# Paired histogram columns with a reordered start, and a third expert layer that keeps weights stationary and sums the experts in PSUM

## The diff under test

Counting: 18 chunks of 24 columns (the last padded with -1). Two edge columns go through one matmul, side by side in its stationary and its streamed operand; the two diagonal blocks of the result hold the counts, and are added after the trip through DRAM. The edges are loaded ahead of the rows, counting is interleaved with the row statistics, and the sortedness test comes after it. GpSimd's addition of a bias row to all rows of `base` becomes a DMA that first writes that row into all of `base_d` and a DMA that adds to it. The table is made ahead of the attention weights' low halves.

Layer 3: the weights are stationary and 448 nodes stream, into two PSUM banks that stay open over all eight experts. The router's weight is multiplied into the layer 2 output on VectorE ahead of its split, with the weights brought through DRAM and broadcast to 128 partitions by a DMA for each expert. The bias of all experts is one product of 24 rows, and the sum is copied out, transposed back in eight pieces, added to the residual, and stored one group later.

```diff
-CH = 25
-NCH = EC // CH
+CH = 24
+NCH = ECP // CH
...
+            sp.dma_start(edg[:, :, :], e3).then_inc(S["edges_in"], 16)
             for i in range(4):
                 sp.dma_start(x_all[:, 7 * i:7 * i + 7, :], xv[:, 7 * i:7 * i + 7, :]).then_inc(S[f"x_in{i}"], 16)
-                if i == 1:
-                    sp.dma_start(edg[:, :, :], e3).then_inc(S["edges_in"], 16)
...
+            sp.wait_ge(S["bo_hi"], 1)
+            sp.wait_ge(S["bo_lo"], 1)
+            for r, part in enumerate((0, 0, 1)):
+                sp.dma_start(bos[EXP * r:EXP * r + EXP, :].bitcast(f32), bo_h[:, part, :].bitcast(f32)).then_inc(S["bo_in"], 16)
+            sp.wait_ge(S["consts"], CONSTS)
+            for i in range(4):
+                sp.dma_start(base_d.rearrange("(t p) d -> p t d", p=P)[:, 7 * i:7 * i + 7, :],
+                             bc_out(T["brow"][:, :], 7)).then_inc(S["base_init"], 16)
             sp.wait_ge(S["cnt_sb"], 1)
-            sp.dma_start(cnt_d.rearrange("(a b) -> a b", b=CB), T["cnt_ab"][:, :]).then_inc(S["cnt_out"], 16)
-            sp.wait_ge(S["cnt_out"], 16)
-            sp.dma_start(T["cnt_t"][:, :], cnt_d.rearrange("(t p) -> t p", p=P)).then_inc(S["cnt_in"], 16)
+            for r in range(2):
+                sp.dma_start(cnt_d[r, :].rearrange("(a b) -> a b", b=CB),
+                             T["cnt_ab"][r:2 * CA:2, CB * r:CB * r + CB]).then_inc(S["cnt_out"], 16)
+            sp.wait_ge(S["cnt_out"], 32)
+            sp.dma_start(T["cnt_t"][:, :, :], cnt_d.rearrange("r (t p) -> t r p", p=P)).then_inc(S["cnt_in"], 16)
...
+            def send_weights(g, last):
+                after(sp, "l2_mul", g * EXP)
+                after(sp, "wr_used", g)
+                sp.wait_ge(S["mt_lo"], mt_count(g, W_AT - last) + 1)
+                settle(sp)
+                sp.dma_start(wt_d.rearrange("k r n -> r k n"), wT[:, :, :]).then_inc(S["wt_out"], 16)
+                sp.wait_ge(S["wt_out"], g * 16 + 16)
+            def load_weight(g, e):
+                settle(sp)
+                sp.dma_start(wb[:, e % 2, :],
+                             wt_d[0:1, TG * e:TG * e + TG, :].rearrange("k t n -> k (t n)").to_broadcast([128, GN]))\
+                    .then_inc(S[f"wb_in{e % 2}"], 16)
...
+            def group(g, prepare, ahead):
+                q, last = g + 1, int(not prepare)
+                send_weights(g, last)
+                load_weight(g, 0)
+                load_rows(g)
+                if ahead:
+                    sp.wait_ge(S["g_ps"], g * 2 + 4)
+                    load_xg(g + 2)
+                if not isinstance(g, int) or g:
+                    store(g - 1)
+                sp.wait_ge(S["wr_used"], g + 1)
+                load_weight(g, 1)
+                for e in range(EXP - 2):
+                    if prepare and e in (1, 2, 4) and (ahead or e < 4):
+                        next_base(q, e // 2)
+                    sp.wait_ge(S["l2_mul"], g * EXP + (e + 1))
+                    load_weight(g, e + 2)
+                if ahead:
+                    next_base(q, 3)
...
@@ gpsimd
             for i in range(4):
                 pool.wait_ge(S["base_mul"], 7 * i + 7)
-                q = x_all[:, 7 * i:7 * i + 7, :]
-                link(pool.tensor_tensor(q, q, bc_out(T["brow"][:, :], 7), ALU.add))
-                pool.dma_start(bv[:, 7 * i:7 * i + 7, :], q).then_inc(S["base_out"], 16)
+                pool.wait_ge(S["base_init"], 64)
+                pool.dma_start(bv[:, 7 * i:7 * i + 7, :], x_all[:, 7 * i:7 * i + 7, :], accum_op=ALU.add)\
+                    .then_inc(S["base_out"], 16)
...
@@ scalar, expert_high and the copy out
-                after(act, name + "_act", m * 2 + 2)
                 if l:
-                    after(act, "y_ps", m * TG)
+                    after(act, "l2_mul", m + 1)
+                    after(act, "l3_done", m)
+                else:
+                    after(act, name + "_act", m * 2 + 2)
...
+            def y_out(g):
+                act.wait_ge(S["l3_done"], (g + 1) * EXP)
+                if not isinstance(g, int) or g:
+                    act.wait_ge(S["mp_ps"], out_count(g - 1) + TG)
+                act.activation(ysb[:, 0, :], YP[0][:, 0:GN], ACT.Copy).then_inc(S["y_evac"], 1)
...
@@ vector, start
+            one_hots(0, 0)
+            row_stats(0)
+            one_hots(1, 1)
+            row_scales(0)
+            row_stats(1)
+            one_hots(2, 0)
...
+            dve.wait_ge(S["bo_hi"], 1)
+            dve.tensor_tensor(bo_h[:, 1, :], bo_f[:, :], bo_h[:, 0, :].bitcast(f32), ALU.subtract)\
+                .then_inc(S["bo_lo"], 1)
...
@@ vector, groups
-            def add_bias(g, t):
-                dve.wait_ge(S["mp_ps"], g * 8 + (t + 5))
-                dve.tensor_tensor(xb[:, t, :], MP, x1[:, t, :], ALU.add).then_inc(S["mp_free"], 1)
-            def add_expert(g, e):
-                for t in range(TG):
...
-                    dve.scalar_tensor_tensor(out=acc[:, t, :], in0=YP[t], scalar=wn[:, t, e:e + 1],
-                                             in1=xb[:, t, :] if e == 0 else acc[:, t, :],
-                                             op0=ALU.mult, op1=ALU.add).then_inc(S["y_used"], 1)
+            def out_add(g, t):
+                dve.wait_ge(S["mp_ps"], out_count(g) + (t + 1))
+                if t == 0:
+                    dve.wait_ge(S["held"], g + 1)
+                dve.tensor_tensor(xb[:, t, :], out_of(g, t), xb[:, t, :], ALU.add).then_inc(S["mp_free"], 1)
+            def hold(g):
+                after(dve, "out_sent", g * 16)
+                dve.tensor_copy(xb[:, :, :], x1[:, :, :]).then_inc(S["held"], 1)
+            def weigh(g, e):
+                m = g * EXP + e
+                after(dve, "l2_act", m * 2 + 2)
+                dve.wait_ge(S[f"wb_in{e % 2}"], (g * (EXP // 2) + (e // 2 + 1)) * 16)
+                dve.tensor_tensor(t2[:, :, :], t2[:, :, :], bc_out(wb[:, e % 2, :], 2), ALU.mult)\
+                    .then_inc(S["l2_mul"], 1)
...
                     cut_low("l1", g, e + 1)
+                    if e == 1:
+                        hold(g)
                     if prepare and e in (1, 2, 4):
                         residual(q, e // 2)
...
+                    weigh(g, e)
                     cut_low("l2", g, e)
                     if prepare and e in (1, 3, 5):
                         agg_cut(q, e // 2 + 1)
-                    add_expert(g, e - 1)
...
@@ tensor, count
-                for j in range(CH):
-                    ins = pe.matmul(CNT[:CA, 0:CB], oneA[:, k, :, j], oneB[:, k, :, j],
-                                    start=first and j == 0, stop=last and j == CH - 1, skip_group_check=True)
+                a2 = oneA[:, k, :, :].rearrange("p a (h j) -> p (a h) j", h=2)
+                b2 = oneB[:, k, :, :].rearrange("p b (h j) -> p h b j", h=2)
+                for j in range(CH // 2):
+                    ins = pe.matmul(CNT[:2 * CA, 0:2 * CB], a2[:, :, j], b2[:, :, :, j],
+                                    start=first and j == 0, stop=last and j == CH // 2 - 1, skip_group_check=True)
...
@@ tensor, layer3
-                for t in range(TG):
-                    w = slice(t * P, t * P + P)
-                    if e and t % 2 == 0:
-                        pe.wait_ge(S["y_used"], m * TG + (t - 2))
+                for c in range(2):
+                    w, out = slice(128 * c, 128 * c + 128), YP[c][:, 0:GN]
                     for k in range(2):
-                        pe.matmul(YP[t], h2[:, 0, k, w], whi[:, e, 2, k, :], start=k == 0, stop=False)
-                        pe.matmul(YP[t], h2[:, 0, k, w], wlo[:, e, 2, k, :], start=False, stop=False)
-                        ins = pe.matmul(YP[t], h2[:, 1, k, w], whi[:, e, 2, k, :], start=False, stop=k == 1)
-                    ins.then_inc(S["y_ps"], 1)
+                        pe.matmul(out, whi[:, e, 2, k, w], h2[:, 0, k, :], start=False, stop=False)
+                        pe.matmul(out, wlo[:, e, 2, k, w], h2[:, 0, k, :], start=False, stop=False)
+                        ins = pe.matmul(out, whi[:, e, 2, k, w], h2[:, 1, k, :], start=False,
+                                        stop=e == EXP - 1 and k == 1)
+                ins.then_inc(S["l3_done"], 1)
+            def bias(g):
+                pe.wait_ge(S["wr_in"], g * 32 + 32)
+                after(pe, "y_evac", g * 2)
+                for c in range(2):
+                    ins = pe.matmul(YP[c][:, 0:GN], bos[:, 128 * c:128 * c + 128],
+                                    wb[0:3 * EXP, 1, :].bitcast(f32r), start=True, stop=False)
+                ins.then_inc(S["wr_used"], 1)
...
-            def bias(g, t, last):
-                small_bank(mt_count(g, W_AT - last) + 1, g * 8 + (4 + t))
-                pe.matmul(MP, wT[:, :], bo4[:, t, :], start=True, stop=True).then_inc(S["mp_ps"], 1)
+            def out_transpose(g, t, last):
+                pe.wait_ge(S["y_evac"], g * 2 + 2)
...
+                for c in range(2):
```

(148 more changed lines are left out.)

118 lines of the change are left out of this document (52 added, 66 removed).

## The computation

```python
xn = layernorm(x)
deg = segment_sum(ones, dst) + 1                       # the graph part counts destinations
g  = gcn(xn @ W.T, deg, src, dst) + b                  # gather by src, sum by dst
x  = x + (a*xn + (1-a)*g) + mix(xn)                    # mix: linear attention over all nodes, then an MLP
z  = layernorm(x)
w  = softmax(z @ Wr + br)                              # 8 experts, one weight per node and expert
h  = relu(bn1(einsum("bfd,edh->bfeh", z, W1) + b1))
h  = relu(bn2(einsum("bfeh,ehk->bfek", h, W2) + b2))
y  = einsum("bfeh,ehd->bfed", h, Wo) + bo
out = x + einsum("bfed,fe->bfd", y, w)
```

## Where the time went without the edit

| quantity | value |
|---|---|
| time, median of 3 | 895.99 us |
| the profiled execution's span | 898.4 us |
| busy share PE / PEld / DVE / ACT / POOL | 89% / 81% / 58% / 50% / 58% |
| PE busy in 290 to 750 us | 460.00 of 460 us |
| PE busy in 820 to 898 us | 68.10 of 78 us |
| edge counting, first one-hot to end of the last | 25.62 to 87.37 us |
| counts back from DRAM, first VectorE instruction on them | 94.47 us |
| table halves written by VectorE | 98.56 to 111.04 us |
| weights, rows and tables written and read by DMA | 104.05 MB |
| 784 KB blocks from SBUF to DRAM, issue to landing, self_d / base_d | 7.1 / 5.1 us |

### One profiled run, no edit

One profiled execution on the slowest core, in us unless ns is written; L12 is line 12 of the kernel. 1 busy time (PEld: TensorE's weight loads), 2 busy tenths in 40 slices (PEclk: granted clock), 3 DMA queues, 4 the chain that ended last, 5 costly groups with the idle time before them and its releaser, 6 DMA issues.

```text
span 898.4 us, 15106 instructions
## 1 busy us (share of the span) xinstructions
PE 799.9 (89%) x4724; PEld 724.4 (81%) x4724; DVE 520.8 (58%) x1091; ACT 448.4 (50%) x746; POOL 518.6 (58%) x527
## 2 busy tenths in 40 slices
PE   0739199996659999999999999999999999998996
PEld 0739167775648999899989998999999998987995
DVE  4896857774474556455655555455455554554453
ACT  2820734541475645555555555555555555454552
POOL 4370467667637677767767776676777777400000
PEclk9999999997869999999999999999999999999998
DMA  9640455555854333533343334433533333200000
GB/s 231 215 143 1 122 166 169 163 159 176 269 182 124 102 105 106 151 109 105 104 144 114 104 109 137 114 102 100 155 104 109 108 109 99 81 1 22 1 1 21
DMA packets 54276, 104.05 MB, mean 116 GB/s; under 512 B 13767, under 2 KB 36839, under 8 KB 54116
## 3 DMA queue, kind: packets, MB, share of 16 engines
q0 software_dynamic: 23520, 65.17, 25.8%
q1 hardware_dynamic: 25684, 26.54, 9.9%
q10 hardware_dynamic: 5040, 11.93, 3.6%
HBM read 84.32 MB, written 19.28 MB: 115 GB/s over the span
## 4 chain that ended last, share of the span: by engine, by line
PE 82%; DVE 6%; DMA 4%; issue 3%; POOL 2%; ACT 1%; SPq 1%; DVEq 0%; POOLq 0%; ACTq 0%; PEldq 0%
PE bank L1338 11%; PE bank L1443 6%; PE bank L1444 6%; PE bank L1445 6%; PE bank L1411 5%; PE bank L1425 5%; PE bank L1412 5%; PE bank L1413 5%; PE bank L1431 5%; PE bank L1426 5%; PE bank L1261 5%; DMA x_all<-x_in 2%; PE bank L1526 2%; POOL G L418 2%; DVE oneB L779 2%
## 5 line engine op out<-in xcount | busy, mean ns | idle before, releaser
L418 POOL DMA_INDIRECT G<-table_d,idx x448 | 466.0, 1040 | 184.1 <-issue 148.0
L617 ACT ACTIVATE t<-bank,bnbi,bnsc 128x448 f32<-128x448 f32 x224 | 156.1, 722 | 160.5 <-PE bank L1431 81.8
L1069 DVE TENSOR_TENSOR h<-t,h 128x896 fp32r<-128x896 f32 x112 | 121.8, 1092 | 192.0 <-ACT h L627 192.0
L627 ACT ACTIVATE h<-t 128x896 fp32r<-128x896 f32 x112 | 105.6, 949 | 68.0 <-PE bank L1445 67.7
L1443 PE MATMUL bank<-whi,h 128*112 128x256 f32 x448 | 130.4, 291 | 3.8 <-DVE acc L1161 3.8
L1444 PE MATMUL bank<-wlo,h 128*112 128x256 f32 x448 | 129.2, 288 | 0.0
L1445 PE MATMUL bank<-whi,h 128*112 128x256 f32 x448 | 129.0, 288 | 0.0
L1338 PE MATMUL bank<-G,oh 128*112 128x512 f16 x448 | 114.8, 400 | 4.6 <-DMA G<-table_d,idx 4.6
L1338 PEld LDWEIGHTS bank<-G,oh 128*112 128x112 f16 x448 | 100.7, 283 | 8.4 <-DMA G<-table_d,idx 4.9
L1411 PE MATMUL bank<-x2T,whi 128*128 128x448 f32 x224 | 89.9, 401 | 0.9 <-DVE x2T L1101 0.9
L1161 DVE SCALAR_TENSOR_TENSOR acc<-bank,wn,acc 112x256 f32<-112x256 f32 x196 | 81.7, 476 | 10.0 <-PE bank L1445 10.0
(11 more groups left out here) (224 smaller groups left out, 1354.9 us busy)
## 6 DMA issues: line engine op xcount, KB each, us to landing
G<-table_d,idx POOLq DMA_INDIRECT x448
xnT_d<-xT ACTq DMA_DIRECT2D x28, 224.0 KB, 2.2
xg<-xnT_d SPq DMA_DIRECT2D x7, 896.0 KB, 5.3
wraw<-wffn_in ACTq DMA_DIRECT2D x7, 768.0 KB, 7.2
x_all<-x_in SPq DMA_DIRECT2D x4, 784.0 KB, 12.1
self_d<-xn SPq DMA_DIRECT2D x4, 784.0 KB, 7.1
base_d<-x_all POOLq DMA_DIRECT2D x4, 784.0 KB, 5.1
table_d<-tb POOLq DMA_DIRECT2D x14, 224.0 KB, 3.7
```

Of the source, the lines that this page charges most:

```text
L418: pool.indirect_dma_start(G[:, u, s, :], None, table_d, bass.IndirectOffsetOnAxis(ap=idx[:, k, u * US + s:u * US + s + 1], axis=0),).then_ ...
L617: act.activation(buf[:, c, :], banks[c][:, 0:GN], ACT.Relu, bias=bnbi[:, l, e, c:c + 1], scale=bnsc[:, l, e, c:c + 1]).then_inc(S[name + " ...
```

## Forecast, written ahead of the run

TensorE, busy without a gap from 290 to 750 us, was taken to bound the kernel by its matmul intervals. Savings of 17 (layer 3) + 8 (bias) - 3 (end) + 11 (start) = 33 us gave 863 us, range 840 to 884.

## On the chip

The kernel now needs 1.3% more time.

The changed kernel takes 906.69 us, the median of 5 executions (904.29 to 911.61), against 895.99 us before. The ratio is 1.0128, with an interval of 1.0096 to 1.0159. The profiled execution spans 909.8 us, where the one before spans 898.4.

The account below looks back on a forecast made before the run.

Parts of the forecast that it names:

- 22 us less: Third layer: 17 us from layer 3 and 8 from the bias, less 3 for last expert, copy out and end transposes.
- The start: Before the groups: counting ends 25 us sooner, near 62 us; 14 taken off for DMA queues, 11 kept.
- What layer 3 saves on TensorE: Layer 3 blocks: 2.79 us becomes 2.48, saving 0.31 us for each of 56 experts, 17 us.
- What the bias saves: Each group: four bias products, 2.4 us, become two products and eight transposes; 1.2 us less, 8 us over 7 groups.
- There the time is the sum of matmul intervals: From 290 to 750 us TensorE is busy without a gap, so its matmul intervals alone make the time.
- The multiplication hidden by TensorE: Between layers 2 and 3: the added 1.09 us on VectorE has over 7 us, so nearly all is hidden.
- The fear: Every layer 3 waits for the added multiplication: 61 us more, about 921 us; ending slower had chance 0.04.

## Looking back

### Why the prediction was wrong

The forecast was 863 us, faster by 33; the kernel takes 906.69 us, slower by 10.7.

The main cause is in the third layer. Put alone into the kernel before, it takes 905.2 us, 7.6 us more than that kernel, where 22 us less were forecast. TensorE does save its time there, but the groups no longer run at TensorE's pace. GpSimd's gathers, stretched by the new multiplication on VectorE, set it together with two new waits for VectorE. Five of the seven groups, from the second MLP product (the one that prepares a group) to the seventh, took 462.7 us before and take 466.3 after. With the multiplication cut to 4 of 448 nodes, and nothing else changed, they take 456.6 and the kernel 892.6 us; with a quarter of the gathers left out they take 456.0. The start, which was to give 11 us, gave none: the first MLP product comes 4.5 us later.

- **What layer 3 saves on TensorE: right.** 17 us were forecast from 0.31 us an expert. Most blocks take 2.44 to 2.56 us, where they took 2.79 to 2.93.
- **What the bias saves: right.** 1.2 us a group was forecast. Bias products and transposes back take 0.60 + 0.73 = 1.33 us a group instead of 2.44.
- **"There the time is the sum of matmul intervals": this step failed.** TensorE was busy without a gap from 290 to 750 us, and I took that for slack everywhere else. GpSimd had little: from 290 to 770 us it waited only 19 us for TensorE, about 3.6 us in a group of 92. The forecast took that much from each group, 2.5 us in layer 3 and 1.2 in the bias, and the longer gathers, 24.6 us over seven groups, took 3.5 us a group from the other side. A second engine stood just behind the first, at a distance that I never read. TensorE now waits 6.6 us for gathered rows in the five groups, and some 3 us more go by the lower clock behind two of these waits.
- **The multiplication hidden by TensorE: true in the groups, and its price came elsewhere.** The fear was that layer 3 would wait for it, 61 us in all. Layer 3 blocks wait 3.7 us in all. But the operation reads two operands from SBUF, and gathers that run beside it take longer: in all 24.6 us more, 1095 ns against 1040 in the mean. The additions that it replaced read one operand from PSUM. They had more VectorE time (81.7 us for 196 of them, against 61.2 us for the 56 multiplications), and yet the kernel with them has its gathers at 1040 ns, and the one with neither, the multiplication cut, at 1030 ns. The additions were also smaller and of another form, so that it is the place of the operands that matters is not shown apart. The Trainium skill says in "SBUF — State Buffer", section "SBUF: two separate sides", that VectorE and GpSimd share one pair of ports to SBUF, which a VectorE operation with two SBUF inputs and a GpSimd operation that reads SBUF take in turn and don't share. The trace agrees that one of the two is held up, the gathers, by 0.5 us for each 1.09 us multiplication.
- **New waits at the start of a group: not in the sum.** VectorE's three copies of the transposed weights put 1.18 us between two of TensorE's transposes, and the transposes back go through one small PSUM bank, where the last of the four waits 1.3 us for VectorE's addition of the one before. With the transposes back and the additions left out the five groups take 472.0 us instead of 466.3, since the gathers hold them; with a quarter of the gathers left out 456.0 us; with both left out 441.6 us. That is 88.3 us a group, or 89.0 with the 0.7 us of the transposes that this run lacks, and my sum of matmul intervals gave 92.5 - 2.5 - 1.2 = 88.8 us. The sum was right for TensorE, and two waits that cover for each other kept it from being reached.
- **The start: the right mechanism, mis-sized.** Counting was to end 25 us sooner, and its last one-hot ended 22.4 us sooner. For two queues, the counts behind the bias row's writes and the table behind the adding DMAs, I took off 14 us to keep 11. What lay between took 27: from 22.4 us sooner to 4.5 us later, at the first MLP product. The counts lost 12.3 us of it (22.4 sooner at the last one-hot, 10.1 when they were back). They were in SBUF at 69.1 us, and the queue sent them from 75.8 on; then their write took 7.0 us to the next step, where it took 1.3 before and takes 4.8 with nothing ahead of it. The table lost most of the rest: its last transfer landed 20.9 us after it was issued, where it took 3.7 before. With the bias row's writes issued at 36 us instead of 71, and so the adding DMAs at 51 instead of 84, the kernel takes 887.5 us, the table's transfers land after 3.6 to 4.0 us, and the first MLP product comes at 211.0 us. The Trainium skill, in "DMA: Bandwidth & Descriptors", section "Queues, rings and completion order", says that a DMA engine takes the descriptors of a ring in their order. The trace agrees for the sync queue: two writes of 12 KB behind four of 784 KB let the next step start 7.0 us after their first issue, and 4.8 us where those had gone out 35 us sooner.

So the start alone could have turned the sign. With its DMAs in another order the changed kernel is faster than the one before by 1.3%, although its groups still take 465.8 us where they took 462.7.

### What to carry to other kernels

When one engine is busy all the time, read the waits of the next busiest before you forecast from the first: the time that it waits for the first, divided by the number of rounds, is the most that a saving can bring while its own work stays as it is. An added operation on SBUF operands can cost an engine that it has no dependence on; compare the mean length of GpSimd's instructions before and after. And when a prologue gets shorter, look at what stands ahead in each DMA queue of the one small transfer that everything waits for.

### What was not expected of the hardware

Pairing two edge columns in one matmul brought almost nothing. A chunk of 25 columns took 25 matmuls and a period of 2.87 us, and a chunk of 24 now takes 12 matmuls and 2.72 us. The weights are twice as wide and a matmul is twice as long in its interval; on the page the mean rises from 294 to 408 ns, and the weight load from 177 to 251 ns. That counting ended 22.4 us sooner came from its start at 9.3 instead of 25.6 us and from the one-hots that GpSimd's addition no longer stretches.

After the routing's 24 products of 8 columns, the granted clock falls to the lower of its two levels, 1.2 of 2.4 GHz, for some 3.5 us in some of the groups. Both kernels show it; here is the layer 3 behind a routing (length, busy us of PE, PEld, DVE, ACT and POOL, then granted clock, DMA share, GB/s), before

```profile
542.00:545.60 3.60, 3.60 (x20) 3.60 (x21) 2.36 (x8) 1.40 (x2) 2.81 (x3) 0.55 0.25 73
```

and after:

```profile
643.70:647.60 3.90, 3.90 (x14) 3.47 (x14) 1.81 (x7) 1.16 (x2) 2.99 (x4) 0.60 0.31 87
```

In the routing itself TensorE is busy without a gap at the full clock. The fall costs about 1.5 us each time, in 2 of the 5 groups before and in 3 of 5 after. Why it comes in some groups and not in others stays open.

The same fall makes a wait for gathered rows dearer than its length. After the change it comes behind the two longest, of 1.97 and 1.92 us, and the eight products that follow take 3.17 and 3.43 us where they take 1.98 undisturbed; TensorE's timeline, and the two windows:

```profile
339.87 3.17 PE L1447 MATMUL bank<-G,oh 128*112 128x512 f16 x8 [1.97 <-DMA G<-table_d,idx]
...
527.92 3.43 PE L1447 MATMUL bank<-G,oh 128*112 128x512 f16 x8 [1.92 <-DMA G<-table_d,idx]
```

```profile
340.70:344.10 3.40, 3.40 (x10) 2.70 (x10) 1.93 (x3) 0.29 (x2) 2.74 (x2) 0.50 0.57 145
528.50:531.90 3.40, 3.40 (x10) 2.64 (x10) 1.93 (x3) 0.60 (x2) 2.79 (x3) 0.51 0.46 131
```
